# A pipelined graph-attention and attention kernel: masks moved from TensorE to VectorE, split products with the high part first, softmax steps in another order

### Which function is being tuned?

```python
def gat(x, W, a):
    Wh = einsum('bnf,hfo->bhno', x, W)
    f1, f2 = Wh @ a[:, :O], Wh @ a[:, O:]
    e = leaky_relu(f1[..., :, None] + f2[..., None, :], 0.01)
    attn = softmax(where(adj > 0, e, -1e9))
    return einsum('bhnm,bhmo->bhno', attn, Wh)

h = elu(gat(x, W_heads, a_heads))               # 4 heads of 256, side by side: 1024 columns
out = elu(gat(h, W_out, a_out))                 # one head
y = relu(out @ w1 + b1) @ w2 + b2 + out
x = layernorm(x + layernorm(y) * gamma + beta)
q, k, v = x @ Wq.T + bq, x @ Wk.T + bk, x @ Wv.T + bv      # 8 heads of 32
attn = softmax(where(adj == 0, -inf, q @ k.T / sqrt(32)))
x = layernorm(x + (attn @ v) @ Wo.T + bo)
```

### Which lines change?

The mask products of both score computations leave TensorE; VectorE adds the mask and takes the minimum of the negated scores tile by tile in one fused operation, in place of the max reduction, and the exponentials take scale -1. Six split products and the product for f_t are made of `high_products` and `low_products`, with the wait for the low part of the data between them (proj is shown; ffn1, wh2, ffn2, q, k and f_t change alike, f_t with one set of weights, and ffn2 takes a wait for hid_high in front). v's product moves ahead of the transposes of add_p, and its copy ahead of theirs; h_t moves from bank b7 to b6. On ScalarE the exponentials of qk come ahead of those of add_p; gat2's high and low parts are made in the next iteration, between the two halves of the slopes and of the leaky scores. On VectorE the normalisation of add_p comes behind the first half of qk's, and y2's statistics behind y's; the second half of qk's minima follows the first at once. Of code that only moves, the place it left is not shown.

```diff
-    ("ffn1", "b4", "D", "hid_high"), ("wh2_0", "b5", "B", "wh2_ready_0"), ("h_t", "b7", "D", "h_t_ready"),
+    ("ffn1", "b4", "D", "hid_high"), ("wh2_0", "b5", "B", "wh2_ready_0"), ("h_t", "b6", "D", "h_t_ready"),
...
-    ("wh_1", "d1", "A", "wh_ready_1"), ("p_t_0", "b5", "A", "p_t_ready_0"), ("p_t_1", "b6", "A", "p_t_ready_1"),
-    ("qk_probs_t_0", "d0", "C", "qk_pt_ready_0"), ("v", "b6", "C", "v_ready"),
+    ("wh_1", "d1", "A", "wh_ready_1"), ("p_t_0", "b5", "A", "p_t_ready_0"), 
+    ("qk_probs_t_0", "d0", "C", "qk_pt_ready_0"), ("v", "b6", "C", "v_ready"), ("p_t_1", "b6", "A", "p_t_ready_1"),
...
+            def high_products(dst, data, weights, stationary):
+
+                for k in range(len(data[0])):
+                    for w in weights:
+                        pair = (data[0][k], w[k]) if stationary else (w[k], data[0][k])
+                        pe.matmul(dst, *pair, start=(k == 0 and w is weights[0]), stop=False)
+
+            def low_products(dst, data, weights, stationary):
+
+                n = len(data[1])
+                for k in range(n):
+                    pair = (data[1][k], weights[0][k]) if stationary else (weights[0][k], data[1][k])
+                    mm = pe.matmul(dst, *pair, start=False, stop=(k == n - 1))
+                return mm
...
                         ps = at(f"add_scores_{hp}")
                         by_graph = ps[:].rearrange("p (h b m) -> p b h m", h=2, b=G)
-                        pe.matmul(ps[:], ident_b[:], mask4[:].rearrange("p a n -> p (a n)"), start=True, stop=True)
                         for b in range(G):
                             pe.matmul(by_graph[:, b], f_t[:, b, :], pick_r[:, 2 * hp:2 * hp + 2, :],
-                                      start=False, stop=False, skip_group_check=True)
+                                      start=(b == 0), stop=False, skip_group_check=True)
                         for h in range(2):
                             mm = pe.matmul(ps[:, h * G * P:(h + 1) * G * P], pick_r[:, HA + 2 * hp + h, :],
                                            f_t[:].rearrange("p b n -> p (b n)"), start=False, stop=True,
...
-                    for b in range(G):
-                        mm = split_product(ps[:, b * F:(b + 1) * F], chunks(mha_t, lambda t, k: t[:, k, b, :]),
-                                           chunks(wp_w, lambda t, k: t[:, k, :]))
+                    for b in range(G):
+                        product = (ps[:, b * F:(b + 1) * F], chunks(mha_t, lambda t, k: t[:, k, b, :]),
+                                   chunks(wp_w, lambda t, k: t[:, k, :]), True)
+                        high_products(*product)
+                        pe.wait_ge(dve_done["mha_t_low"], n_e)
+                        mm = low_products(*product)
...
                 if A:
                     wh_product(0)
+                if C:
+                    pe.wait_ge(*read("v", it))
+                    ps = at("v")
+                    for b in range(G):
+                        mm = split_product(ps[:, b * F:(b + 1) * F], chunks(x1_t, lambda t, k: t[:, k, b, :]),
+                                           chunks(wv_w, lambda t, k: t[:, k, :]))
+                    mm.then_inc(pe_done["v_done"], 1)
                 if it.first(1):
                     wh_product(1)
                 if A:
...
                     pe.wait_ge(dve_done["f2_t_ready"], n_b)
-                    pe.matmul(ps[:, 0:G * P], ident_b[:], mask4[:, 0:G, :].rearrange("p a n -> p (a n)"),
-                              start=True, stop=True)
                     pe.matmul(ps[:, 0:G * P], pick2_r[:, 1, :], f2_t[:].rearrange("p b n -> p (b n)"),
-                              start=False, stop=True, skip_group_check=True).then_inc(pe_done["add2_scores_done"], 1)
+                              start=True, stop=True).then_inc(pe_done["add2_scores_done"], 1)
                 if C:
                     qk_probs_transposed(1)
...
+                def slope(hp):
+                    act.wait_ge(pe_done[f"add_scores_done_{hp}"], n_a)
+                    act.activation(flat(add_p[:, 2 * hp:2 * hp + 2], "h b m"), at(f"add_scores_{hp}")[:], ACT.Copy,
+                                   scale=SLOPE).then_inc(act_done[f"slope_{hp}"], 1)
+
+                if A:
+                    slope(0)
+                if D:
+                    act.wait_ge(dve_done["gat2_ready"], n_d)
+                    act.activation(gat2_gp[0][:], gat2_g, ACT.Copy).then_inc(act_done["gat2_high"], 1)
+                if A:
+                    slope(1)
...
-                        a = act.activation(t, t, ACT.Exp, bias=add_max[:, j:j + 1], accum_out=add_sum[:, j:j + 1])
+                        a = act.activation(t, t, ACT.Exp, bias=add_max[:, j:j + 1], scale=-1.0,
+                                           accum_out=add_sum[:, j:j + 1])
                     a.then_inc(act_done[f"add_exp_{hp}"], 1)
...
-                if A:
-                    add_exp(0)
...
-                if A:
-                    add_exp(1)
+                if C:
+                    qk_exp(0)
                 if D:
                     act.wait_ge(pe_done["h_t_done"], n_d)
                     act.activation(h_res[:].rearrange("p b n -> p (b n)"), at("h_t")[:], ACT.Copy)\
                         .then_inc(act_done["h_t_ready"], 1)
...
-                if C:
-                    qk_exp(0)
+                if C:
                     qk_exp(1)
+                if A:
+                    add_exp(0)
+                    add_exp(1)
...
                 if A:
                     wh_copy(0)
+                if C:
+                    act.wait_ge(pe_done["v_done"], n_c)
+                    act.activation(v_s[:].rearrange("p b h d -> p (b h d)"), at("v")[:], ACT.Copy)\
+                        .then_inc(act_done["v_ready"], 1)
+                if A:
                     for hp in range(HA // 2):
                         act.wait_ge(pe_done[f"p_t_done_{hp}"], n_a)
                         act.activation(add_pt[:, 2 * hp:2 * hp + 2].rearrange("p h b m -> p (h b m)"),
...
+                def leaky(hp):
+                    dve.wait_ge(act_done[f"slope_{hp}"], n_a)
+                    p2 = flat(add_p[:, 2 * hp:2 * hp + 2], "h b m")
+                    dve.tensor_tensor(p2, at(f"add_scores_{hp}")[:], p2, ALU.max)\
+                        .then_inc(dve_done[f"leaky_{hp}"], 1)
+
+                def add_minus_max(hp):
+                    dve.wait_ge(dve_done[f"leaky_{hp}"], n_a)
+                    dve.memset(gap[:, 2 + hp:3 + hp], 0.0)
+                    for j in range(hp * HA // 2 * G, (hp + 1) * HA // 2 * G):
+                        p = add_p[:, j // G, j % G, :]
+                        d = dve.tensor_tensor_reduce(out=p, in0=p, in1=mask4[:, 0, :], scale=-1.0, scalar=3e38, op0=ALU.add,
+                                                     op1=ALU.min, accum_out=add_max[:, j:j + 1])
+                    d.then_inc(dve_done[f"add_max_{hp}"], 1)
+
+                if A:
+                    leaky(0)
+                if D:
+                    dve.wait_ge(act_done["gat2_high"], n_d)
+                    dve.tensor_tensor(flat(gat2_gp[1][:], "k b n"), flat(gat2_g, "k b n"),
+                                      flat(gat2_gp[0][:], "k b n").bitcast(F32), ALU.subtract).then_inc(dve_done["gat2_low"], 1)
...
                 if C:
                     qk_minus_max(0)
+                    qk_minus_max(1)
+                if D:
+                    dve.wait_ge(act_done["hid_high"], n_d)
+                    dve.tensor_tensor(flat(hid_p[1][:], "k b n"), flat(hid[:], "k b n"),
+                                      flat(hid_p[0][:], "k b n").bitcast(F32), ALU.subtract).then_inc(dve_done["hid_low"], 1)
+                if B:
+                    dve.wait_ge(dve_done["gat_high_1"], n_b)
+                    dve.tensor_tensor(flat(gat_gp[1][:, 1], "k n"), gat_g[:, 1, :], flat(gat_gp[0][:, 1], "k n").bitcast(F32),
+                                      ALU.subtract).then_inc(dve_done["gat_low_1"], 1)
                 if E:
...
-                if C:
-                    qk_minus_max(1)
-                if E:
-                    dve.wait_ge(dve_done["y2_ready"], n_e)
-                    row_stats(y2[:, g["E"].base % 2], stats2, dve_done["y2_stats"])
+                if A:
+                    add_minus_max(0)
+                    add_minus_max(1)
...
+                if E:
+                    dve.wait_ge(dve_done["y2_ready"], n_e)
+                    row_stats(y2[:, g["E"].base % 2], stats2, dve_done["y2_stats"])
+                def wh2_values(b):
+                    dve.wait_ge(pe_done[f"wh2_done_{b}"], n_b)
+                    dve.tensor_tensor(wh2[:, b], at(f"wh2_{b}")[:, 0:F + 2], colsum[:], ALU.subtract)\
+                        .then_inc(dve_done[f"wh2_ready_{b}"], 1)
+
+                if D:
+                    mean_variance(mv, stats, dve_done["y_mv"])
+                if B:
+                    wh2_values(0)
+                if C:
```

(99 more changed lines are left out.)

34 lines of the change are left out of this document (removed).

### What does the profiler show before the change?

How to read it: one execution, slowest core, us unless ns; L and a number is a source line. 1 busy time by engine, 2 the same in 40 slices (tenths; PEclk the granted TensorE clock), 3 DMA queues, 4 the chain that set the end, 5 groups by cost and what they waited for, 6 DMA issues and landing times.

```text
span 1135.7 us, 27187 instructions
## 1 busy us (share of the span) xinstructions
PE 1095.1 (96%) x9686; PEld 1019.2 (90%) x9718; DVE 909.3 (80%) x2738; ACT 887.3 (78%) x2734; POOL 384.3 (34%) x496
## 2 busy tenths in 40 slices
PE   9889999999999999999999999999999999999874
PEld 8779999999999999999999999999999999999763
DVE  4668888888888888888888888888888888888754
ACT  5557887788888778788877878887787888788654
POOL 1333233342323343333334333333433233342421
PEclk8999999999999999999999999999999999999988
DMA  8000010000000000000000000000000000000000
GB/s 280 20 20 14 17 30 29 2 29 29 28 28 28 28 0 28 28 28 28 28 27 1 28 28 28 28 28 16 12 28 28 28 28 28 9 9 20 10 11 29
DMA packets 27875, 32.35 MB, mean 28 GB/s; under 512 B 2694, under 2 KB 23434, under 8 KB 27578
## 3 DMA queue, kind: packets, MB, share of 16 engines
q1 hardware_dynamic: 27184, 31.47, 8.7%
q10 hardware_dynamic: 650, 0.34, 0.1%
HBM read 23.41 MB, written 8.39 MB: 28 GB/s over the span
## 4 chain that ended last, share of the span: by engine, by line
PE 93%; DVE 3%; ACT 1%; issue 1%; DMA 0%; POOL 0%; ACTq 0%; POOLq 0%; DVEq 0%
PE b L392 40%; PE d L392 16%; PE d L589 10%; PE d L563 5%; PE d L448 3%; PE b L670 3%; PE b L649 3%; PE b L548 2%; PE b L416 2%; PE b L623 1%; PE b L604 1%; PE b L419 1%; PE b L502 1%; PE b L414 1%; PE b L659 1%
## 5 line engine op out<-in xcount | busy, mean ns | idle before, releaser
L741 ACT ACTIVATE qk_p<-d,qk_max 128x128 f32<-128x128 f32 x512 | 178.9, 411 | 2.5 <-DVE qk_max L1004 2.5
L907 POOL TENSOR_TENSOR h_res<-h_res,b_r 128x256 f32<-128x256 f32 x64 | 47.1, 756 | 304.2 <-ACT h_res L732 304.2
L884 POOL TENSOR_TENSOR vare<-mv,eps 128x2 f32<-128x2 f32 x96 | 62.1, 647 | 250.6 <-DVE mv L967 250.6
L392 PE MATMUL b<-wo_w_high,gat_gp_high 128*128 128x258 f32 x512 | 145.0, 283 | 1.7 <-issue 1.3
L392 PE MATMUL b<-wo_w_high,gat_gp_low 128*128 128x258 f32 x512 | 144.6, 282 | 0.0
L392 PE MATMUL b<-wo_w_low,gat_gp_high 128*128 128x258 f32 x512 | 144.2, 282 | 0.0
L751 ACT ACTIVATE wh<-d 128x1024 f32<-128x1024 f32 x64 | 65.6, 1025 | 91.6 <-PE d L392 91.6
L1004 DVE CUSTOM_DVE_ANT_0 d<-d,mask 128x128 f32<-128x128 f32 x512 | 130.1, 325 | 2.0 <-issue 2.0
L932 POOL TENSOR_TENSOR gat_gp_low<-gat_g,gat_gp_high 128x1024 fp32r<-128x1024 f32 x32 | 76.2, 2381 | 161.7 <-ACT gat_gp_high L831 161.7
L589 PE MATMUL d<-add_pt,wh 128*128 128x128 f32 x1024 | 128.0, 278 | 2.0 <-ACT wh L751 2.0
L741 ACT ACTIVATION_READ_ACCUMULATOR qk_p<-d,qk_max 128x1 f32 x512 | 129.4, 253 | 0.0
(11 more groups left out here) (186 smaller groups left out, 3565.4 us busy)
## 6 DMA issues: line engine op xcount, KB each, us to landing
x_in<-in_xT SPq DMA_DIRECT2D x32, 256.0 KB, 2.9
x_res<-in_x SPq DMA_DIRECT2D x32, 256.0 KB, 2.9
out_x<-out_s SPq DMA_DIRECT2D x32, 256.0 KB, 2.2
gat_g<-in_W_headsT SPq DMA_DIRECT2D x1, 1024.0 KB, 5.3
wh<-in_W_heads SPq DMA_DIRECT2D x2, 512.0 KB, 9.0
qk_p<-in_W_outT SPq DMA_DIRECT2D x1, 1024.0 KB, 10.9
shared<-in_W_out SPq DMA_DIRECT2D x1, 1024.0 KB, 13.3
qk_pt<-in_w SPq DMA_DIRECT2D x2, 256.0 KB, 9.0
```

The costliest lines, as they stand in the source:

```text
L392: mm = pe.matmul(dst, lhs[a][k], rhs[b][k], start=(k == 0 and i == 0), stop=(k == n - 1 and i == 2))
L741: a = act.activation(qk_p[:, r, ob, b, :], at(f"qk_scores_{half}")[:, j * P:(j + 1) * P], ACT.Exp, bias=mx[:, j:j + 1], scale=-1.0, accum_ ...
L884: pool.tensor_tensor(vare[:], var, eps[:], ALU.add).then_inc(vare_ready, 1)
L907: p = pool.tensor_tensor(h_res[:, b], h_res[:, b], b2_r[:], ALU.add)
```

### What were the times without the change?

| | |
|---|---|
| time, median of 3 runs | 1139.37 us (1137.47 to 1139.64) |
| the profiled execution's own time | 1137.51 us |
| its span in the trace | 1135.7 us |
| TensorE (PE) busy | 1095.1 us, 96% |
| VectorE (DVE) busy | 909.3 us, 80% |
| ScalarE (ACT) busy | 887.3 us, 78% |
| GpSimd (POOL) busy | 384.3 us, 34% |
| mean granted TensorE clock | 0.988 |
| share of TensorE in the chain that ended last | 93% |

### Did it help?

The kernel now needs 2.7% more time.

The changed kernel took 1170.63 us (median of 4 runs, 1168.75 to 1171.34) where the kernel before took 1139.39 us: 1.0273 times as long, with a 95% interval of 1.0258 to 1.0289. It is slower by 31 us.

A forecast was written before the change was run, and what follows sets the result against it. TensorE was taken to bound the kernel, busy for all 200 us of the steady window. 1139.4 - 18.6 (masks) - 5 (later waits) + 13 (wait for bank b6) = about 1129 us, range 1117 to 1139.

The forecast's parts named there:

- a way to the other side: add_p's exponentials, then wh's and v's copies, 0.6 us later per iteration; TensorE waits 1.0 us; 1150 us, slower 0.10.
- The masks' columns are won: Mask products leaving TensorE, two of 512 columns and one of 256, save 0.58 us per iteration, 18.6 us over 32.
- Later waits for the low parts give 5 us: Reordered split products keep their matmuls; later waits give perhaps 0.1 us per iteration and 2 us at the ends.
- A new wait of 0.4 us for v's copy out of bank b6: TensorE at p_t_1 waits until ScalarE has copied v out of b6: some 0.4 us per iteration, 13 us.
- The normalised add_p comes at about the time when it is wanted, and mostly hides: Normalised add_p, its exponentials last on ScalarE, comes about when p_t_0 wants it, mostly hidden in the b6 wait.
- it fits: VectorE's ten fused mask-and-minimum tiles, less reductions, add at most 3.3 us per iteration on 28.0 of some 33 us.

### Why was the prediction wrong?

The prediction was 1129 us with a range of 1117 to 1139; 1170.6 us was measured. It named a way to the other side, with the exponentials of add_p and the copies behind them 0.6 us late on ScalarE and TensorE waiting 1.0 us; it sized that at 1150 us and gave slower 10%. That is one part of what happened; VectorE's queue, the slower tiles and the copy that v's move uncovers are not in it.

**The cause.** The new order of the softmax work and the new place of v's product cost 30 to 31 us: with them undone and all else of the change kept the kernel took 1140.6 us, and with the masks put back on TensorE and the new order kept 1167.3 us. In both places TensorE comes to data that are not there. First, the exponentials of add_p now stand behind all sixteen of qk's on ScalarE and its normalisation behind the first half of qk's on VectorE, so that in each iteration TensorE stands for 0.93 us before its transposes. The work up to there takes 0.99 us more than before, v's matmuls apart, and the transposes that follow the wait 0.07 us more. Second, v's matmuls, which stood between the first layer's product wh and the attention product that reads its copy, no longer cover that copy of 1.02 us: 0.28 us, read from the trace and not tested by a run of its own. Against that stand 0.37 us that the rest of the iteration got shorter, with the masks gone. 0.99 + 0.07 + 0.28 - 0.37 = 0.97 us, times 32 iterations 31 us.

**"The masks' columns are won": right in kind, a third too large.** 0.58 us per iteration was summed from 0.23 us per 512 columns. The part of the iteration that holds the mask products got shorter by 0.44 us with the masks moved alone, and by 0.45 us between the changed kernel with the masks on TensorE and without: 14 us in place of 18.6.

**"Later waits for the low parts give 5 us": about right.** With the high part first alone the kernel took 1136.0 us beside 1140.1 us.

**"A new wait of 0.4 us for v's copy out of bank b6": the wrong wait.** The copy ended at 516.85, ahead of the normalised add_p at 516.92, so it cost nothing of its own. Where TensorE's wait was shortened (1157.5 us, with add_p normalised ahead of qk) the copy ended about when TensorE came to the half that needs the bank, and added no wait that the trace shows.

**"The normalised add_p comes at about the time when it is wanted, and mostly hides": the step that failed.** It was given no term of its own. The reason named was ScalarE's order, and that alone would already have cost about 0.4 us: the exponentials end at about 514.9, and 1.52 us from there to the transposes, as in the kernel with add_p normalised ahead of qk, make 516.4, where TensorE was free at 516.05. VectorE's queue was only compared by its load ("it fits", 28.0 + 3.3 of 33 us), and it does fit: it is busy for 173.6 of 200 us. But it runs without a gap from 504 to 516.9, and the normalisation stands at the end of that run. It made TensorE wait 0.93 us per iteration, where the prediction had some 0.4 us for bank and data together. Two things put the normalisation so late: qk's normalisation ahead of it (with the two exchanged the kernel took 1157.5 us, 13 us less), and h_res, whose copy stands behind qk's exponentials on ScalarE and whose addition on GpSimd thus ran just when VectorE's new tiles read SBUF; two of the eight tiles took 0.81 us, not 0.28 us (with that addition cut short the kernel took 1152.2 us, 18 us less). Either step brings the transposes to the same 16.4 to 16.5 us after qk's scores, where ScalarE sets them: of the wait of 0.93 us about half is VectorE's queue, half ScalarE's order.

**The uncovered copy of wh** wasn't in the prediction; it had wh's copy late only behind late exponentials. The move of v was priced by what it adds ahead of the transposes, not by what it stops covering behind.

**The masks on VectorE** are not the main cause, but they don't pay either: 1170.6 us against 1167.3 in the new order (a difference within the noise) and, in the old order and with a few further moves, 1140.6 us against 1136.0. In the new order the two sides nearly cancel: with the masks back on TensorE add_p's transposes come 0.52 us earlier in each iteration, and the mask products take 0.45 us. Moved alone (1157.0 us) they delayed VectorE's addition y2, whose bank h_t's transposes wanted; in the old order with h_t in another bank (1140.6 us) they still used up what the products had given. Why that kernel gains nothing is read from its trace only (waits for VectorE at two banks, 0.33 and 0.27 us per iteration against 0.45 us won), not tested.

### What carries over to other kernels?

Busy shares don't say whether work can move to an engine with room: write down, for each step that the bounding engine waits for, when its data are ready and what stands ahead of it in the queue of *every* engine that it passes, and count the readers that free a bank among these steps. A product that moves has two prices, what it delays and what it no longer covers. When one engine's work is moved, look at what GpSimd then runs beside VectorE's instructions with two operands in SBUF.

### What did the runs show of the hardware?

A fused tile of 128 x 128 (mask added and minimum taken) with add_p and the mask in SBUF takes 0.21 us from start to start and one on scores in PSUM 0.25 us. While GpSimd ran an addition of two SBUF tensors, the first took about 0.75 us, about as long as one such addition (1.62 us for two); with GpSimd's addition cut to one column the mean of all 256 was 283 ns. The Trainium skill, "SBUF — State Buffer", section "Who interferes with whom", says that a VectorE instruction with two SBUF inputs contends with a GpSimd instruction that reads SBUF, and that one with at most one SBUF input (outside its 2-port modes) does not. The traces agree: 0.81 us against 0.28 us for the first kind. For the second there is the kernel with only the masks moved, where the same addition runs beside tiles on scores in PSUM:

```profile
512.04 1.60 POOL L905 TENSOR_TENSOR h_res<-h_res,b_r 128x256 f32<-128x256 f32 x2 [9.97 <-ACT h_res L730]
...
512.98 0.34 DVE L1005 CUSTOM_DVE_ANT_0 d<-d,mask 128x128 f32<-128x128 f32 x1
```

None of the 512 such tiles of that kernel took over 0.344 us.

ScalarE's exponentials of add_p are listed with 396 ns in the mean before and 502 ns after, though inside a run of them they start 0.38 to 0.40 us apart in both: for these pairs the distance of starts is the price, not the duration.
